# A decoder layer on one core: two alternating sets of score banks, and the maximum over pairs of keys

### Which function is being tuned?

```python
q_hk = (hidden_q @ Wq.T).reshape(b, s, H, K)
q_big = jnp.einsum('bshk,hkq->bshq', q_hk, w_kc_q)
kv_rope = kv_c * cos[None] + _rotate_half(kv_c) * sin[None]
q_r = jnp.einsum('bshq,hqr->bhsr', q_big, W_qr)
k_r = jnp.einsum('bld,hdr->bhlr', kv_rope, W_kr)
scores = jnp.einsum('bhsr,bhlr->bhsl', q_r, k_r)
attn = jax.nn.softmax(scores, axis=-1)
ctx_c = jnp.einsum('bhsl,bld->bhsd', attn, kv_rope)
ctx_lat = jnp.einsum('bhsd,hkd->bshk', ctx_c, w_kc_kv)
out = ctx_lat.reshape(b, s, H * K) @ Wo.T
```

### What does the change do?

The scores alternate between banks 0, 1 and 2, 3: a tile adds to the scores of two tiles before, and the difference keys are formed over two tiles. The tiles of a group are taken in pairs (7 steps k for 13 tiles). The maximum is taken over pairs of keys 836 apart: max(a, b) = b' + max(a' - b', 0). One product gives the difference (`kgap`), ScalarE writes its Relu to `above`, a second product in the same banks 6, 7 gives the other key's scores, and VectorE adds and takes the maximum in one instruction. There are 8 such rounds to a group, of 418 pairs each; 11 rounds are done ahead of the loop, and they stay 11 ahead. Everything else in PSUM (query projection, column sums, key transposes, transposed maxima) shares bank 5 in a fixed order, `misc`. GpSimd combines the two sums as before, at the start of the next group; `add_up` follows at step 2 of it, and the read-outs at step 3. The key rotation on GpSimd is cut into six pieces between its additions.

```diff
+HEAD = 6
+CW = 418
+NW = 2 * CW
+ROUNDS = QT
+AHEAD = 11
+GROUPS = 7
+SLOTS = 8
...
+        PIECES = ((0, 1, 2, 3), (4, 5, 12), (6, 7, 8, 9), (10, 11))
+        KEYS_AT = {(1, 0): 0, (1, 4): 1, (1, 6): 2, (2, 0): 3, (2, 4): 4, (2, 6): 5, (3, 0): 6, (3, 4): 7}
+
+        def tiles_of(k):
+            return (2 * k, 2 * k + 1) if k < HEAD else (KT - 1,)
+
+        def round_in(g, slot):
+            r = SLOTS * g + slot + AHEAD
+            return r if r < ROUNDS * G else None
+
+        def slot_of(k):
+            return k if k < 4 else k + 1
+
+        def key_job(g, k):
+            return KEYS_AT.get((g % UNITS, k)) if g // UNITS + 1 < B else None
...
+        misc = [("QP", 0), ("QP", 1), ("MT", 0)]
+        for g in range(G):
+            for k in range(GROUPS):
+                if k == 2 and g:
+                    misc.append(("SUM", g - 1))
+                if k == 4 and g + 2 < G:
+                    misc.append(("QP", g + 2))
+                if key_job(g, k) is not None:
+                    misc.append(("KP", 8 * (g // UNITS + 1) + key_job(g, k)))
+                if k == 5 and g + 1 < G:
+                    misc.append(("MT", g + 1))
+        misc.append(("SUM", G - 1))
+
+        def misc_free(eng, user):
+            n = misc.index(user)
+            if n == 0:
+                return
+            kind, u = misc[n - 1]
+            if kind == "QP":
+                eng.wait_ge(s_qlo, u + 1)
+            elif kind == "MT":
+                eng.wait_ge(s_mrow, u + 1)
+            elif kind == "SUM":
+                eng.wait_ge(s_rec, u + 1)
+            else:
+                keys_read(eng, u // 8, u % 8)
...
             def scores(g, kt):
                 n, b, m = KT * g + kt, g // UNITS, P if kt < KT - 1 else LAST
+                bank = 2 * (n % 2)
                 if kt == 0:
                     pe.wait_ge(s_qlo, g + 1)
-                if n:
-                    pe.wait_ge(s_exp, n)
+                if n >= 2:
+                    pe.wait_ge(s_exp, n - 1)
                 else:
-                    evacuated(pe, user[0])
-                    evacuated(pe, user[1])
+                    evacuated(pe, user[bank])
+                    evacuated(pe, user[bank + 1])
                     evacuated(pe, ("KD", 3))
                 if kt == 0 and g % UNITS == 0 and g:
                     pe.wait_ge(s_klo, 4 * b)
@@ -390,86 +433,100 @@
                 for w, q in ((dhi, qhi), (dlo, qhi), (dhi, qlo)):
                     for half in range(2):
                         rows = slice(64 * half, 64 * half + 64)
-                        last = mm(ps[0:m, half, :], w[rows, b % 2, at], q[rows, g % 2, :],
-                                  start=kt == 0 and w is dhi and q is qhi, stop=kt > 0 and q is qlo, skip_group_check=True)
-                if kt == 0:
-                    if g == 0:
-                        pe.wait_ge(s_const, 2)
-                    pe.wait_ge(s_mq, 64 * (g + 1))
+                        last = mm(ps[0:m, bank + half, :], w[rows, b % 2, at], q[rows, g % 3, :],
+                                  start=kt < 2 and w is dhi and q is qhi, stop=kt >= 2 and q is qlo, skip_group_check=True)
+                if kt < 2:
+                    if kt == 0:
+                        if g == 0:
+                            pe.wait_ge(s_const, 2)
+                        pe.wait_ge(s_mq, 64 * (g + 1))
                     for half in range(2):
                         rows = slice(64 * half, 64 * half + 64)
-                        last = mm(ps[:, half, :], pick[rows, :], mneg[rows, :], start=False, stop=True, skip_group_check=True)
+                        last = mm(ps[:, bank + half, :], pick[rows, :], mneg[rows, :], start=False, stop=True, skip_group_check=True)
                 last.then_inc(s_sc, 1)
...
+            def project_queries(g, t):
                 b, u = g // UNITS, g % UNITS
-                if g >= 1:
-                    pe.wait_ge(s_mrd, NCHUNK * g)
-                if g == 0:
+                if t == 0:
+                    misc_free(pe, ("QP", g))
+                if g == 0 and t == 0:
                     evacuated(pe, ("LT2", 1))
-                    for bank in range(3, 8):
+                    for bank in range(5, 8):
                         evacuated(pe, early_user[bank])
-                if g == 1:
-                    pe.wait_ge(s_qlo, 1)
-                for t in range(2):
-                    for k in range(KD):
-                        last = mm(ps[:, 6, t * S:(t + 1) * S], A_sb[:, k, u * 256 + t * P:u * 256 + (t + 1) * P],
-                                  hT[:, k, b * S:(b + 1) * S], start=k == 0, stop=k == KD - 1)
-                last.then_inc(s_qp, 1)
-
-            def max_chunk(g, i):
-                c, b = NCHUNK * g + i, g // UNITS
-                if i == 0:
-                    pe.wait_ge(s_qhi, g + 1)
-                    if g == 0:
-                        evacuated(pe, ("K", 3))
-                    elif g % UNITS == 0:
-                        pe.wait_ge(s_khi, 4 + 8 * (b - 1) + 4)
-                if i == 1:
-                    pe.wait_ge(s_qlo, g + 1)
-                if i >= 2 or g:
-                    pe.wait_ge(s_mrd, c - 1)
-                t, part = divmod(i, 4)
+                for k in range(KD):
+                    last = mm(ps[:, 5, t * S:(t + 1) * S], A_sb[:, k, u * 256 + t * P:u * 256 + (t + 1) * P],
+                              hT[:, k, b * S:(b + 1) * S], start=k == 0, stop=k == KD - 1)
+                if t == 1:
+                    last.then_inc(s_qp, 1)
+
+            def max_chunk(r, keys):
+                g, i = divmod(r, ROUNDS)
+                b, (t, part) = g // UNITS, divmod(i, 2)
+                if keys is kgap:
+                    if i == 0:
+                        pe.wait_ge(s_qhi, g + 1)
+                        if g == 0:
+                            evacuated(pe, ("KS", 1))
+                        elif g % UNITS == 0:
+                            pe.wait_ge(s_kgap, 2 * b)
+                    if r:
+                        pe.wait_ge(s_mrd, r)
+                else:
+                    pe.wait_ge(s_above, r + 1)
                 at = slice(part * CW, part * CW + CW)
                 for half in range(2):
                     rows = slice(64 * half, 64 * half + 64)
-                    last = mm(ps[:, 4 + 2 * (c % 2) + half, 0:CW], qhi[rows, g % 2, t * P:(t + 1) * P],
-                              khi[rows, b % 2, at], start=True, stop=True)
+                    last = mm(ps[:, 6 + half, 0:CW], qhi[rows, g % 3, t * P:(t + 1) * P], keys[rows, b % 2, at],
+                              start=True, stop=True)
                 last.then_inc(s_mch, 1)
 
             def transpose_max(g):
-                pe.wait_ge(s_mx, g + 1)
-                nc.tensor.transpose(ps[0:QT, 3, 0:P], mx[:, :], ident[:, :]).then_inc(s_mt, 1)
+                pe.wait_ge(s_mrd, ROUNDS * (g + 1))
+                misc_free(pe, ("MT", g))
+                nc.tensor.transpose(ps[0:QT, 5, 0:P], mxs[:, g % 2, 1, :], ident[:, :]).then_inc(s_mt, 1)
 
             def add_up(g):
                 pe.wait_ge(s_acc, g + 1)
-                if g + 1 < G:
-                    pe.wait_ge(s_mrow, g + 2)
+                pe.wait_ge(s_const, 3)
+                misc_free(pe, ("SUM", g))
                 for r in range(2):
-                    last = mm(ps[64 * r:64 * r + 64, 3, :], ones64[:, :], accD[:, g % 2, r * 512:r * 512 + 512],
+                    last = mm(ps[64 * r:64 * r + 64, 5, :], ones64, accD[:, g % 2, r * 512:r * 512 + 512],
                               start=True, stop=True)
                 last.then_inc(s_sum, 1)
...
             for g in range(G):
-                for kt in range(KT):
-                    scores(g, kt)
-                    if g + 1 < G:
-                        for i in chunks_beside(kt):
-                            max_chunk(g + 1, i)
-                    if kt == KT - 1 and g + 2 < G:
-                        project_queries(g + 2)
-                    if KT * g + kt > 0:
-                        context(KT * g + kt - 1)
-                    if kt == 2 and g:
+                for k in range(GROUPS):
+                    if k == 4:
+                        r = round_in(g, 4)
+                        if g + 2 < G:
+                            project_queries(g + 2, 0)
+                        if r is not None:
+                            max_chunk(r, kgap)
+                        if g + 2 < G:
+                            project_queries(g + 2, 1)
+                        if r is not None:
+                            max_chunk(r, khi)
+                    r = round_in(g, slot_of(k))
+                    for kt in tiles_of(k):
+                        scores(g, kt)
+                    if r is not None:
+                        max_chunk(r, kgap)
+                    if k == 0:
+                        if g:
+                            context(KT * g - 2)
+                            context(KT * g - 1)
```

(254 more changed lines are left out.)

146 lines of the change are left out of this document (66 added, 80 removed).

### What does the profiler show before the change?

The page is one execution under the profiler, slowest core; times in us unless marked ns, Lnnn a source line. Parts: engine busy times, 40 slices in busy tenths (PEclk is TensorE's granted clock), DMA queues, the critical chain, the costliest instruction groups (busy, mean ns, idle before and its releaser), DMA issues.

```text
span 971.4 us, 12862 instructions
## 1 busy us (share of the span) xinstructions
PE 893.7 (92%) x4784; PEld 510.2 (53%) x4784; DVE 588.2 (61%) x784; ACT 394.0 (41%) x526; POOL 349.6 (36%) x169
## 2 busy tenths in 40 slices
PE   6899896999996999996999999999999999999998
PEld 3576542434433434432444434333587777777776
DVE  3547674686783876784776876784345444444444
ACT  3234443444443454442444444445325333333332
POOL 0400066544447543547443543544311121212120
PEclk9999997999997999998999999999999999999999
DMA  9120000000000000000000000000110111111111
GB/s 307 66 88 1 19 1 1 1 1 1 19 1 1 1 1 1 19 1 1 0 1 2 1 2 1 0 2 0 38 38 22 56 39 55 43 52 56 38 38 44
DMA packets 8879, 25.70 MB, mean 26 GB/s; under 512 B 1440, under 2 KB 1952, under 8 KB 8736
## 3 DMA queue, kind: packets, MB, share of 16 engines
q1 hardware_dynamic: 8832, 25.06, 7.8%
HBM read 23.87 MB, written 1.05 MB: 26 GB/s over the span
## 4 chain that ended last, share of the span: by engine, by line
PE 71%; DVE 10%; POOL 6%; ACT 5%; issue 5%; DMA 1%; SPq 1%; ACTq 0%; DVEq 0%; POOLq 0%
PE ps L393 14%; PE ps L652 13%; PE ps L413 12%; PE ps L676 8%; DVE mxp L1105 4%; PE ps L449 4%; ACT big L781 3%; PE ps L620 3%; DVE big L1133 2%; PE ps L429 2%; PE ps L664 2%; PE ps L540 2%; PE ps L462 2%; POOL big L1015 1%; PE ps L374 1%
## 5 line engine op out<-in xcount | busy, mean ns | idle before, releaser
L781 ACT ACTIVATE big<-ps 128x1024 f32<-128x1024 f32 (+1 forms) x208 | 212.8, 1023 | 279.3 <-PE ps L393 251.3
L1105 DVE TENSOR_REDUCE mxp<-ps 128x2 f32<-128x804 f32 x256 | 246.3, 990 | 112.2 <-PE ps L449 111.3
L413 PE MATMUL ps<-big,kvn 128*64 128x512 f32 (+1 forms) x832 | 226.3, 622 | 0.2 <-ACT big L781 0.2
L1015 POOL TENSOR_TENSOR big<-big 128x1024 f32<-128x1024 f32 x64 | 156.9, 2452 | 156.1 <-ACT big L781 156.1
L393 PE MATMUL ps<-arr 64*128 64x512 f32 (+1 forms) x1248 | 202.4, 429 | 7.4 <-ACT big L781 6.1
L393 PEld LDWEIGHTS ps<-arr 64*128 64x128 f32 (+1 forms) x1248 | 100.3, 183 | 168.1 <-ACT big L781 112.6
L652 PE MATMUL ps<-arr 128*128 128x512 f32 x600 | 146.1, 392 | 0.3 <-issue 0.2
L1133 DVE TENSOR_TENSOR big<-big 128x1024 f32<-128x1024 f32 (+1 forms) x80 | 108.8, 1360 | 32.5 <-ACT big L781 32.5
L652 PEld LDWEIGHTS ps<-arr 128*128 128x128 f32 x600 | 109.6, 189 | 21.4 <-issue 0.4
L1043 POOL TENSOR_TENSOR arr<-big,arr 128x768 fp32r<-128x768 f32 x25 | 45.8, 1832 | 203.3 <-ACT arr L888 203.3
L449 PE MATMUL ps<-arr 64*128 64x402 f32 x512 | 86.1, 370 | 26.8 <-DVE mxp L1105 26.5
(11 more groups left out here) (139 smaller groups left out, 741.1 us busy)
## 6 DMA issues: line engine op xcount, KB each, us to landing
big<-in_ffw SPq DMA_DIRECT2D x25, 448.0 KB, 3.2
big<-in_wq SPq DMA_DIRECT2D x4, 512.0 KB, 14.0
big<-in_wo SPq DMA_DIRECT2D x4, 512.0 KB, 6.0
kraw<-in_ctxk SPq DMA_DIRECT2D x4, 416.0 KB, 3.3
big<-in_wkcq SPq DMA_DIRECT2D x4, 384.0 KB, 13.2
x_sb<-in_x SPq DMA_DIRECT2D x2, 512.0 KB, 6.5
arr<-mrow SPq DMA_DIRECT2D x64, 2.0 KB
out<-x_sb SPq DMA_DIRECT2D x4, 256.0 KB, 2.1
```

The source lines that it names most:

```text
L413: last = mm(ps[64 * r:64 * r + 64, 2, :], kvn[0:m, (g // UNITS) % 2, kt, 0, :], probs[0:m, n % 4, r * 512:r * 512 + 512], start=kt == 0, s ...
L781: acts(probs[0:m, n % 4, :].rearrange("p (h q) -> p h q", h=2), ps[0:m, 0:2, :], ACT.Exp).then_inc(s_exp, 1)
L1015: nc.gpsimd.tensor_tensor(accP, accP, probs[:, n % 4, :], ALU.add).then_inc(s_addP, 1)
L1105: V.reduce_max(mxp[:, part, :, t], ps[:, bank:bank + 2, 0:CW], AX.X).then_inc(s_mrd, 1)
```

### How long did it take before?

| | us |
|---|---|
| median of 3 runs (971.3 to 974.46) | 973.73 |
| the profiled execution: time, span | 973.28, 971.4 |
| TensorE busy, mean granted clock 0.985 | 893.7 (92%) |
| VectorE, ScalarE, GpSimd busy | 588.2, 394.0, 349.6 |
| `mneg` products (L401) of the second and the last group start at | 145.0, 663.0 |
| VectorE's maximum of a chunk (L1105, 804 columns), each | 0.99 |

### What was expected?

The prediction took TensorE as the limit in the attention loop. From 973.7 us it took off 63 and added 67 (44, 15 and 8), about 978 us, range 952 to 1,012.

### Did it help?

The edit cost 3.1% of the run time.

The changed kernel takes 1,002.78 us (median of 4 runs, 1,001.22 to 1,003.3) against 972.51 us for the kernel before beside it: a ratio of 1.0307, 95% interval 1.0282 to 1.0331. It is 3.1% slower. The profiled execution's span is 1,000.7 us, and TensorE's mean granted clock in it is 0.959, where it was 0.985.

What follows compares the result with a forecast made beforehand.

Steps and rivals of the forecast that it cites:

- What the change removes: Attention loop: waits for VectorE's maxima, GpSimd's combine and the exponential nearly all go; with lost clock, some 63 us back.
- the exponential: Score products' wait for the exponential, 7.4 us in the loop; a second set of score banks removes it.
- some clock: TensorE's clock lost after the long idles in the attention loop, about 6 us, counted as given back.
- The wait at the shared bank: Bank 5, group 4: query projection waits for the reciprocal of the sums, about 3.4 us, 13 times, 44 us.
- The negated maxima: They pass behind a pair maximum and a 2.42 us transfer: 1 us of waiting, 15 times, 15 us.
- The rounds ahead of the loop: Eleven serial maximum rounds before the attention loop add about 8 us.
- The two named ways out: 950 us if ScalarE and VectorE run ahead, halving the bank's wait; 1,010 us if the pair maximum takes 1 us.

### Why was the prediction wrong?

The forecast was 978 us: 973.7, less 63 for waits that go, plus 67 for a new wait (44), later maxima (15) and rounds ahead of the loop (8). The kernel took 1,002.78 us. The main cause of the 30 us by which it is slower is a wait that the change itself puts in: the query projection shares a PSUM bank with the column sums and waits, 13 times, until the sums' reciprocal has been formed. With the sums moved one step earlier and nothing else changed, the kernel took 945.41 us where the changed kernel took 1,002.78 and the kernel before 974.92 (972.51 when it was timed beside the changed kernel). So this wait alone cost some 57 us and turned a gain of 3% into a loss of 3%. A second, smaller cause is the start of the loop, 14.4 us later, because 11 maximum rounds run ahead of it (a round: a product, its Relu on ScalarE, a second product, two maxima on VectorE).

- **What the change removes.** The forecast was 63 us: the waits for VectorE's maximum, for GpSimd's combine and for the exponential, and some clock. Right for these waits: 54.4 us of them in the loop before (25.9 + 22.4 + 6.1), and none is left. The 7.4 us that the forecast took for the exponential are all the idle time before the score products; 6.1 us of it ended with the exponential. The new rounds wait for their own Relu and maxima, 10.4 us, which the forecast had at nothing.
- **The wait at the shared bank.** Forecast as 3.4 us, 13 times, 44 us. Right in place and count: 37.7 us, 13 times. Of the engines it names, the trace shows VectorE as the one that set the length: 11 waits were 2.6 to 2.8 us, from TensorE's last product over two maxima (1.04 us) and the two passes of the reciprocal (0.71 and 0.76 us), while ScalarE was ready 0.15 to 0.36 us earlier. The forecast had 1.25 us for the maxima and 1.149 us for the last pass. Two waits were 4.4 us, where that pass took 2.56 us because it started early in a GpSimd addition.
- **What failed: the price of that wait.** The forecast counted only its length. It cost 57.5 us of the loop for 37.7 us of idle time, since TensorE's granted clock fell behind the waits. In one of them it was 1.00 up to the wait and 0.58 in the 4.1 us after it, and four products of the projection took 2.07 us instead of 1.13. Over the loop the same products took 531.9 us of busy time with the wait and 508.2 us without it, 23.7 us more. The loop's granted clock was 0.94 with the wait and 0.99 without it. When the wait was removed and TensorE was kept for 33.7 us with products instead, the loop grew by 30.0 us only and its clock stayed at 0.99. The profile before had shown the effect: the column-sum products behind a 7.5 us wait took twice their time (1.98 us against 1.03). The forecast put this down as a gain, 6 us, and left it out of the cost. The Trainium skill, "TensorE: Matmul & The Clock Gate", section "What's actually happening", says that the array's clock passes at half rate until activity releases it; the 0.58 behind the wait agrees with that.
- **The negated maxima.** Forecast 1 us, 15 times, 15 us; measured 14.0 us, 15 times, where 1.3 us had been before: 12.7 us added. Right.
- **The rounds ahead of the loop.** Forecast 8 us, measured 14.4 us: mis-sized. A round there is a chain (product, Relu of 0.86 us, product, two maxima of 0.59 to 0.65 us) through one pair of banks, and TensorE, ScalarE and VectorE each take it in program order between other work; the granted clock in the 57 us up to the loop's start was 0.89, before it was 1.00. The size differs between executions: in that with the column sums moved, which does the same work up to there, the loop began at 124.88 us and not at 127.44. With these rounds cut to 16 of 418 columns the loop began at 112.80 us, as before the change, and the kernel took 989.11 us.
- **The two named ways out.** The forecast named 950 us, if VectorE and ScalarE ran so far ahead that the wait is halved, and 1,010 us, if the pair maximum took 1 us. They did not run that far ahead (37.7 us of 44), and the pair maximum was not slow: 0.59 and 0.65 us where 0.6 was estimated. That 1,002.78 us lies within the stated range (952 to 1,012) is therefore luck: what its upper end was meant for did not happen.

In sum: idle time in the loop rose by 5.4 us (56.8 to 62.2), where the forecast's terms give 2 (44 and 15 added, 57 removed); busy time rose by 9.7 us (522.2 to 531.9), where it was to fall by 6; the start moved by 14.4 us and not by 8. Busy time without the shared-bank wait fell, by 14.0 us (522.2 to 508.2). And with the column sums moved the change gained 29.5 us, where the forecast without that wait comes to 40 (63 less 15 and 8). The place of the new wait was read rightly; the sum missed mainly by the clock behind it, then by the start and the rounds' own waits.

### What carries over to other kernels?

Where a bank is handed round between jobs, follow the reader's chain to its end, over all engines in program order: here the reader stood on VectorE behind two maxima that only TensorE's last product released, and one step more between the two jobs of the bank was four changed lines for some 57 us. Price an idle of TensorE at more than its length when the clock is seen to drop behind it; in this loop it was 1.5 us for each idle microsecond, while products in its place cost no more than their own time. The rounds pulled ahead of this loop cost 14.4 us where 8 were counted: work that leaves a loop loses what hid it there, so count it as a chain.

### What did the runs show of the hardware?

- TensorE slowed behind 12 of the 13 waits, most of them of 2.6 us: one of the two halves of the projection took 1.86 to 2.08 us there, where it takes 1.13 us at full clock. Behind one wait, of 2.8 us, both halves took 1.13 us; why it was spared stays open.
- VectorE's last pass of the reciprocal (L1252: two operands of 512 columns, both in SBUF) took 0.69 us in the one case with no GpSimd addition beside it (731.74 us). In the 15 others it started inside such an addition and ended 0.54 to 0.55 us after it, whenever it had started: 0.76 us when it began late, 2.56 us when it began early. The 1,149 ns of the kernel before came about in the same way. The pass ahead of it (L1251), with one operand in PSUM, took 0.68 us beside the same additions. The Trainium skill, "SBUF — State Buffer", section "🔬 SBUF: two separate sides", calls the port pair that the two engines share an exclusive lock: a VectorE operation with two SBUF inputs is blocked by a GpSimd operation that reads SBUF and started first, for the whole of that instruction. The trace agrees.

```profile
335.64 2.36 POOL L1113 TENSOR_TENSOR big<-big 128x1024 f32<-128x1024 f32 x1 [1.21 <-ACT big L846]
...
337.78 0.76 DVE L1252 SCALAR_TENSOR_TENSOR big<-big 128x512 f32<-128x512 f32 x1
```

- The instruction that adds two operands and takes their maximum along the row took 0.59 us for 418 columns (0.65 us with a starting value from SBUF) and 0.08 us to read the result out, about the pace of a plain addition with one operand in PSUM (L1251, 0.68 us for 512 columns).
